# A graph-network stack: GpSimd waits for landed rows in front of every second group of gathers

## The chip, the cores and the metric

The kernel runs on one core of one Trainium2 chip. The metric is the device time of one execution in microseconds. Three timed runs of the kernel before gave a median of 3619.7 us (3617.65 to 3622.22). Engines are named as in the profile: PE is TensorE, DVE is VectorE, ACT is ScalarE, POOL is GpSimd, SP is SyncE, which here only issues DMAs.

## The reference

Four layers of a graph network run over 3125 nodes with 128 features and 53125 edges, sorted by target node. Each layer normalizes the node rows, applies a graph operation and adds the result to `x`. Two of the layers are attention layers, with three attention passes in all: the first layer (a graph attention with one score per edge) and the last one (two transformer convolutions with four heads, one after the other). Cut to what one transformer convolution computes:

```python
q, k, v = x @ Wq + bq, x @ Wk + bk, x @ Wv + bv      # per node, 4 heads of 32
e = ea @ We                                          # per edge, from its weight
kj, vj = k[src] + e, v[src] + e                      # rows gathered by source node
alpha = einsum('ehc,ehc->eh', q[dst], kj) / sqrt(32)
amax = segment_max(alpha, dst)
p = exp(alpha - amax[dst])
out = segment_sum(vj * p / segment_sum(p, dst)[dst], dst) + x @ Ws + bs
```

The first layer does the same with a score `leaky_relu(s_i[dst] + s_j[src])`. Between them lie a relational convolution (`proj[src, type]` summed by target) and two graph convolutions (`h[src]` with degree weights, summed by target): the three linear passes.

## The kernel before, in words

The edges are cut into tiles of 128, four tiles make a group (512 edges), eight groups a chunk; there are 104 groups in 13 chunks (`NG`, `NCH`). Each pass goes over all 104 groups once. Node tables are computed first, stored to HBM, and the rows of the source nodes come back by indirect DMAs that GpSimd issues: one for each tile, 128 rows, four for each group. A row of the first attention pass is 132 floats wide (table `gat_rows`), one of the two later passes 256 floats, key and value side by side (`key_value_rows`). These are the gathers of line 532. The linear passes have gathers of their own, of 128 floats a row (line 549).

The gathered rows lie in a ring in on-chip memory: 24 slots of one group in the first attention pass, 15 in the two later ones (`RSLOTS`). Slot `s % slots` has a semaphore `gathered[...]` of its own, which the four gathers of a group raise by 64 in all when they have landed; `landed(k, s)` is its value once group `s` of pass `k` is there.

An attention pass is a pipeline in steps, one group a step, written out by hand for each engine with semaphores:

- SP loads for each group the query rows of the four windows of target nodes (`query_window`, four slots, so about three groups ahead), and for each pair of groups a row of target places.
- ScalarE builds one-hot matrices from the places; TensorE multiplies them with the window, which spreads the queries over the edges (tile QX).
- VectorE waits for the rows of group `s` to have landed (`products(s)`; in the first pass `scores(c)` waits for the eight groups of a chunk), multiplies queries and keys, and sums them by head.
- Once a chunk, scores go through a chain of small steps between VectorE and TensorE that finds the maximum of each target node, and ScalarE takes exponentials.
- Twelve groups behind (`LAG`), VectorE makes the messages of a group from the value rows (`messages`, which raises `msg_ready`), TensorE sums them by target into NU and the denominators into MTB, and VectorE adds both to the sums kept on chip (`add_sums`, `sums_transposed` and `extra_sums_transposed`, through the helper of line 834).

What sets the order around the change: GpSimd's program is a plain list. In an attention pass it goes through the groups in order (`attention_gathers`). From group `slots` on it waits, in front of the four gathers of a group, until the messages of the group that was in the slot before are done (`msg_ready`); there are also two single waits inside a pass, for a region of the ring that something else used before. It waits for nothing else. All DMAs of GpSimd go to one software queue, q0 in the profile; the DMAs of SP go to q1. The DMA engines serve both.

Of the kernel before, what the change touches and what calls it, by code (L numbers as in the profile page):

```python
# [31 lines left out]
def gnn_stack_kernel(nc, A, out):  # L32
# [50 lines left out]
    with ctx:  # L83
# [5 lines left out]
        def sem(name):  # L89
            return ctx.enter_context(nc.semaphore(name))  # L90
# [180 lines left out]
        gathered = [sem(f"gathered{g}") for g in range(max(RSLOTS))]  # L271
# [12 lines left out]
        for n in range(8):  # L284
            slots = min(NSLOT, 4096 // (TABW[n] * GROUPS[n][0]))
# [51 lines left out]
        def in_slot(s, ring_size):  # L337
            return s // ring_size + 1

        def landed(k, s):  # L340
            slot = s % RSLOTS[k]
            before = sum(-(-(NG - slot) // RSLOTS[j]) for j in range(k) if slot < RSLOTS[j])
            return 16 * TPG * (before + in_slot(s, RSLOTS[k]))

        def rows_of(a, s):
            rows = ring[:, 0:RSLOTS[a["k"]] * TPG * a["width"]].rearrange("p (t w) -> p t w", w=a["width"])
            at = TPG * ((s + FIRST_SLOT[a["k"]]) % RSLOTS[a["k"]])
            return rows[:, at:at + TPG, :]
# [145 lines left out]
        def _(pool):  # L494
# [23 lines left out]
            def attention_gathers(n, a):  # L518

                for slot in range(NSLOT):  # L520
                    pool.wait_ge(S[f"tstored{slot}"], TOTAL[n][slot])
                slots = RSLOTS[a["k"]]
                for s in range(NG):
                    if a["k"] == 0 and s == slots - FIRST_SLOT[0]:
                        pool.wait_ge(S["prep_done"], 1)
                    if a["k"] and s == at_stage // (TPG * a["width"]):
                        for slot in range(NSLOT):
                            pool.wait_ge(S[f"tstored{slot}"], TOTAL[n + 1][slot])
                    if s >= slots:
                        pool.wait_ge(S["msg_ready"], att_base(a) + s - slots + 1)  # L530
                    for t in range(TPG):
                        pool.indirect_dma_start(  # L532
                            out=rows_of(a, s)[:, t, :], out_offset=None, in_=a["table"],
                            in_offset=bass.IndirectOffsetOnAxis(ap=srcI[:, TPG * s + t:TPG * s + t + 1].bitcast(u32), axis=0)
                        ).then_inc(gathered[s % slots], 16)
# [35 lines left out]

            pool.wait_ge(S["idx_ready"], 1)
            attention_gathers(0, ATT[0])
            pool.wait_ge(S["fin_psum"], NBK)
            pool.memset(numS[:, 0:NV], 0.0).then_inc(S["zeroed"], 1)
# [5 lines left out]
            pool.wait_ge(S["hT_all"], 2 * NCHK)  # L581
            pool.memset(numS[:, 0:NV], 0.0).then_inc(S["zeroed"], 1)
            attention_gathers(KV[0], ATT[1])
            edge_parts(0)
            pool.wait_ge(S["ext_psum"], 2)
            pool.memset(extS[:, 0:NV], 0.0).then_inc(S["ext_zeroed"], 1)
            pool.wait_ge(S["fin_psum"], 4 * NBK)
            pool.memset(numS[:, 0:NV], 0.0).then_inc(S["zeroed"], 1)
            attention_gathers(KV[1], ATT[2])
            edge_parts(1)  # L590

# [1080 lines left out]
```

## Time and profile before

| | |
|---|---|
| timed runs, median of 3 | 3619.7 us |
| the profiled execution: span from first to last instruction, the only time it has | 4373.3 us |
| PE busy | 2772.5 us, 63% of the span |
| POOL busy | 2378.9 us, 54% |
| DVE busy | 2080.3 us, 48% |
| ACT busy | 1555.8 us, 36% |
| granted TensorE clock, mean | 0.771 of full speed |
| q0 (gathers) | 211.77 MB, 18.5% of the DMA engines' time |
| q1 (windows, places, tables) | 143.69 MB, 12.7% |

The profile is one execution with the hardware profiler on. A row of the waits names an engine and a line, who ended its idle time, and then the total, the number and the longest of these waits in us; "remote" stands for an end that belongs to no instruction in the profile, "issue" for idle time in which the engine waited for nothing that the profile shows. In the timeline a row gives the start, the busy time, the engine, the line and the operation with the tiles that it writes and reads, and in brackets the idle time ahead of it and who ended it. The attention passes take, by the first and last gather, 93.4 to 798.7 us, 2799.0 to 3498.3 us and 3587.9 to 4287.1 us of the span.

### The profile page before, as it was taken

Reading aid. Unit: us, or ns where it says so; the run is one execution under the profiler, and the core shown is the slowest. Engines: PE = TensorE matmul, PEld = TensorE weight load, DVE = VectorE, ACT = ScalarE, POOL = GpSimd, SP = SyncE. Lnnn points to the kernel's source line nnn. Section 1 sums busy time; section 2 is a strip of 40 time slices with the busy share of each in tenths; the row PEclk is TensorE's granted clock in tenths of the full one; section 3 lists DMA queues with packets and bytes.
Section 4 is the critical chain, followed back from the end, with each engine's and each line's share of the span. In section 5 each row is a group of like instructions: output and inputs, shape, how many; then the busy total and the mean of one; then the engine's idle time right before and its main releaser. Section 6 shows DMA issues by size and latency. Waiting matters only on the chain.

```text
span 4373.3 us, 52346 instructions
## 1 busy us (share of the span) xinstructions
PE 2772.5 (63%) x15364; PEld 2066.4 (47%) x15364; DVE 2080.3 (48%) x4427; ACT 1555.8 (36%) x3919; POOL 2378.9 (54%) x2449
## 2 busy tenths in 40 slices
PE   3168777882333356787767777547677673666667
PEld 2056555642232343555535555335555553555555
DVE  5034334542222245565545666335556562555557
ACT  2044444540000033333343333234445422454443
POOL 1745555116666636666466665345666634666663
PEclk9986667885555567898878899567778785888777
DMA  4322222131111112222122221344555525455551
GB/s 87 69 56 60 59 58 61 27 126 49 46 47 48 45 54 53 52 54 53 39 74 53 53 54 39 94 129 136 143 145 142 142 65 138 134 147 144 140 140 42
DMA packets 351657, 360.74 MB, mean 82 GB/s; under 512 B 125199, under 2 KB 274390, under 8 KB 351382
## 3 DMA queue, kind: packets, MB, share of 16 engines
q0 software_dynamic: 89600, 211.77, 18.5%
q1 hardware_dynamic: 255638, 143.69, 12.7%
q10 hardware_dynamic: 6148, 1.93, 0.3%
q8 instruction: 139, 2.28, 0.2%
q14 instruction: 132, 1.07, 0.1%
HBM read 327.08 MB, written 30.26 MB: 82 GB/s over the span
## 4 chain that ended last, share of the span: by engine, by line
PE 39%; another core or an unknown queue 23%; DVE 16%; issue 14%; ACT 3%; SPq 2%; DMA 1%; DVEq 1%; ACTq 0%; POOL 0%; POOLq 0%
PE QX L1368 19%; PE NU L1368 12%; PE MTB L1368 6%; DVE sums_transposed L834 4%; DVE extra_sums_transposed L834 2%; DVE gathered_rows L834 2%; SPq L436 1%; DVE query_key_products L834 1%; DVE messages L834 1%; PE MID L1368 1%; DVE scan_scores L981 1%; DVE messages L1008 1%; ACT window_distance L698 1%; ACTq L601 0%
## 5 line engine op out<-in xcount | busy, mean ns | idle before, releaser
L532 POOL DMA_INDIRECT gathered_rows<-key_value_rows,src_index x832 | 841.2, 1011 | 614.6 <-DVE messages L834 330.7
L834 DVE TENSOR_TENSOR sums_transposed<-sums_transposed,NU 128x512 f32 x624 | 425.6, 682 | 1164.4 <-remote 804.9
L549 POOL DMA_INDIRECT gathered_rows<-gcn_rows,src_index x720 | 682.9, 949 | 472.7 <-issue 195.4
L1368 PE MATMUL NU<-gathered_rows 128*128 128x128 f32 x2496 | 451.8, 318 | 492.9 <-DVE sums_transposed L834 369.3
L1368 PEld LDWEIGHTS NU<-gathered_rows 128*128 128x128 f32 x2496 | 416.7, 226 | 533.6 <-DVE sums_transposed L834 397.5
L532 POOL DMA_INDIRECT gathered_rows<-gat_rows,src_index x416 | 397.6, 956 | 391.8 <-DVE messages L1008 192.7
L1368 PE MATMUL MTB<-edge_node_onehot,edge_factors 128*8 128x128 f32 (+1 forms) x2496 | 461.2, 317 | 220.8 <-DVE extra_sums_transposed L834 189.6
L549 POOL DMA_INDIRECT gathered_rows<-relation_rows,src_relation_index x416 | 397.1, 955 | 209.9 <-issue 120.1
L1368 PE MATMUL NU<-edge_node_onehot,messages 128*128 128x128 f32 x2496 | 491.7, 328 | 28.2 <-issue 27.9
L794 ACT ACTIVATE gathered_rows<-iota_window,dst_in_window_by_edge 128x128 f32<-128x128 f32 x832 | 265.1, 389 | 613.0 <-remote 422.3
L1368 PEld LDWEIGHTS NU<-edge_node_onehot,messages 128*128 128x128 f32 x2496 | 444.7, 238 | 49.2 <-issue 38.3
L729 ACT ACTIVATE edge_node_onehot<-iota_window,dst_in_window_by_edge 128x128 f32<-128x128 f32 x1248 | 394.8, 387 | 140.1 <-remote 111.7
L1368 PEld LDWEIGHTS MTB<-edge_node_onehot,edge_factors 128*8 128x8 f32 (+1 forms) x2496 | 225.8, 101 | 374.4 <-DVE extra_sums_transposed L834 208.5
L1368 PE MATMUL QX<-query_window,gathered_rows 128*128 128x384 bf16 x1120 | 251.5, 373 | 142.4 <-DVE gathered_rows L834 81.8
L1368 PE MATMUL QX<-query_window,node_edge_onehot 128*128 128x132 f32 (+1 forms) x1248 | 209.0, 309 | 194.7 <-issue 133.8
L834 DVE TENSOR_TENSOR extra_sums_transposed<-extra_sums_transposed,MTB 8x512 f32 (+1 forms) x312 | 209.8, 673 | 232.4 <-remote 157.4
L698 ACT ACTIVATE window_distance<-dst_in_window_row,minus_partition 128x512 bf16<-128x512 bf16 x312 | 224.1, 718 | 254.3 <-issue 91.5
L1368 PEld LDWEIGHTS QX<-query_window,node_edge_onehot 128*128 128x128 f32 x1248 | 184.8, 226 | 226.4 <-issue 222.0
L709 ACT COPY query_edge_term<-QX 128x16 f32<-128x16 f32 x208 | 37.9, 182 | 707.7 <-DVE query_key_products L834 614.5
L1368 PE MATMUL QX<-query_window,relation_weights 128*128 128x132 f32 x832 | 185.7, 393 | 124.7 <-issue 68.8
L1368 PE MATMUL NU<-start_penalty,zero_weights 128*128 128x384 bf16 x624 | 241.3, 387 | 3.7 <-issue 3.7
L649 ACT ACTIVATE inverse_deviation<-window_distance,epsilon 128x5 f32<-128x5 f32 (+2 forms) x24 | 7.1, 298 | 649.9 <-DVE window_distance L880 649.9
(294 smaller groups left out, 4378.0 us busy)
## 6 DMA issues: line engine op xcount, KB each, us to landing
query_window<-query_rows SPq DMA_DIRECT2D x832, 66.0 KB
dst_in_window_row<-dst_in_window SPq DMA_DIRECT2D x156, 256.0 KB
gathered_rows<-key_value_rows,src_index POOLq DMA_INDIRECT x832
relation_rows<-gathered_rows SPq DMA_DIRECT2D x25, 512.0 KB
gathered_rows<-gcn_rows,src_index POOLq DMA_INDIRECT x720
dst_in_window_row<-src_place_and_block SPq DMA_DIRECT2D x28, 256.0 KB
gathered_rows<-gat_rows,src_index POOLq DMA_INDIRECT x416
query_window<-gat_target_scores SPq DMA_DIRECT2D x416, 2.0 KB
```

The lines of the kernel that those rows point to most:

```text
L436: sp.dma_start(qwin[:, s % QS, t, 0:a["ww"]].bitcast(u8), win[ds(bases[t], P * row)].rearrange("(p w) -> p w", w=row)).then_inc(qwin_in[s ...
L532: pool.indirect_dma_start(out=rows_of(a, s)[:, t, :], out_offset=None, in_=a["table"], in_offset=bass.IndirectOffsetOnAxis(ap=srcI[:, TPG ...
L549: pool.indirect_dma_start(out=linear_rows(p["k"], k)[:, t, :], out_offset=None, in_=p["table"], in_offset=bass.IndirectOffsetOnAxis(ap=p[" ...
L649: act.activation(rstd[:, s:e], mv[:, s:e, 1], ACT.Sqrt, bias=eps_t[:]).then_inc(S["sqrt_done"], 1)
L698: own.step(act.activation(STa[:, s % 2, :], drow_sb[:, half, q:q + TPG * P], ACT.Square, bias=neg_iota_p[:]))
L709: act.copy(qwe[:, s // GPC % 2, :, TPG * g:TPG * (g + 1)].rearrange("p h t -> p t h"), QX[s % 2][:, :, D:D + HEADS]).then_inc(S["qwe_kept" ...
L729: last = act.activation(to[:, t, :], iota_j[:], ACT.Square, bias=dstP[:, TPG * s + t:TPG * s + t + 1], scale=-1.0)
L794: last = act.activation(to[:, t, :], iota_j[:], ACT.Square, bias=dstP[:, TPG * k + t:TPG * k + t + 1], scale=-1.0)
L834: return dve.tensor_tensor(o, x, y, op)
L981: d.step(dve.tensor_reduce(alphax[:, :, TPG * g:TPG * g + TPG].rearrange("p h t -> p t h"), prod[:, s % 2, :].rearrange("p (t h d) -> p t ...
L1008: last = dve.tensor_scalar(msg[:, s % 2, t, :], v[:, t - t0, 0, :], pe8[:, s // GPC % 2, 0, at + t:at + t + 1], None, ALU.mult)
L1368: return pe.matmul(o, l, r, start=start, stop=stop)
```

## The change

Two lines are added in `attention_gathers`. In front of the gathers of every even group but the first, GpSimd waits until all four gathers of the group before, the odd one, have landed. The wait is on the semaphore and the value on which VectorE waits for these rows. It holds in all three attention passes; the linear passes have another function and are not touched. Nothing is removed, and no instruction changes its place on any engine.

```diff
                     if s >= slots:
                         pool.wait_ge(S["msg_ready"], att_base(a) + s - slots + 1)
+                    if s and s % 2 == 0:
+                        pool.wait_ge(gathered[(s - 1) % slots], landed(a["k"], s - 1))
                     for t in range(TPG):
                         pool.indirect_dma_start(
```

## Rows read from the trace of the kernel before

**Rows 1.** Head of the profile's page: the span

```profile
span 4373.3 us, 52346 instructions
```

**Rows 2.** The chain that ended last, share of the span by engine

```profile
PE 39%; another core or an unknown queue 23%; DVE 16%; issue 14%; ACT 3%; SPq 2%; DMA 1%; DVEq 1%; ACTq 0%; POOL 0%; POOLq 0%
```

**Rows 3.** Waits of the whole span: us in total, times, longest us

```profile
DVE sums_transposed L834 <- remote: 804.9, 128, 22.5
...
POOL gathered_rows L532 <- DVE messages L834: 330.7, 87, 42.4
...
POOL gathered_rows L549 <- remote: 202.7, 83, 5.8
POOL gathered_rows L532 <- DVE messages L1008: 192.7, 43, 31.8
...
POOL gathered_rows L549 <- PE NU L1368: 32.5, 18, 2.1
```

**Rows 4.** Timeline around 3105 us, PE and DVE: start, busy us, instruction

```profile
3101.59 0.27 PE L1368 MATMUL NU<-edge_node_onehot,messages 128*128 128x128 f32 x1 [1.07 <-issue]
...
3105.96 0.69 DVE L834 TENSOR_TENSOR sums_transposed<-sums_transposed,NU 128x512 f32 x1 [8.88 <-remote]
```

**Rows 5.** Busy time of one chunk: window, length, PE, PEld, DVE, ACT, POOL, clock, DMA

```profile
3056.46:3109.29 52.83, 36.12 (x223) 28.83 (x222) 29.63 (x68) 25.83 (x68) 33.13 (x32) 0.76 0.50 141
```

**Rows 6.** Groups by line, line 532: count, busy us, mean ns, idle before

```profile
L532 POOL DMA_INDIRECT gathered_rows<-key_value_rows,src_index x832 | 841.2, 1011 | 614.6 <-DVE messages L834 330.7
...
L532 POOL DMA_INDIRECT gathered_rows<-gat_rows,src_index x416 | 397.6, 956 | 391.8 <-DVE messages L1008 192.7
```

**Rows 7.** Timeline of POOL, two gathers in a row and a pause

```profile
3157.26 0.95 POOL L532 DMA_INDIRECT gathered_rows<-key_value_rows,src_index  x1 [0.30 <-issue]
3161.79 0.94 POOL L532 DMA_INDIRECT gathered_rows<-key_value_rows,src_index  x1 [3.58 <-DVE messages L834]
```

**Rows 8.** Timeline of DVE: products at a chunk's first and fifth step

```profile
3107.49 0.67 DVE L834 TENSOR_TENSOR query_key_products<-QX,gathered_rows 128x512 f32<-128x512 f32 x1
...
3128.57 0.67 DVE L834 TENSOR_TENSOR query_key_products<-QX,gathered_rows 128x512 f32<-128x512 f32 x1
```

**Rows 9.** Last gather; q0 packets, MB, share in 3139.36:3139.76, 3139.76:3142.20, 3159.80:3160.00

```profile
3137.41 0.95 POOL L532 DMA_INDIRECT gathered_rows<-key_value_rows,src_index  x1 [0.30 <-issue]
...
q0 software_dynamic: 30, 0.06, 39.8%
...
q0 software_dynamic: 1, 0.00, 0.0%
...
q0 software_dynamic: 2, 0.00, 5.2%
```

**Rows 10.** First pass: a last gather, and q0 in 400.38:400.88

```profile
398.43 0.94 POOL L532 DMA_INDIRECT gathered_rows<-gat_rows,src_index  x1 [0.30 <-issue]
...
q0 software_dynamic: 14, 0.00, 1.6%
```

**Rows 11.** DMA issues: count, KB each, median us to landing

```profile
query_key_products<-in_L_gnn_W_dram ACTq DMA_DIRECT2D x4, 64.0 KB, 6.6
```

**Rows 12.** Timeline of POOL: first gather behind the filled ring, each attention pass

```profile
246.43 1.22 POOL L532 DMA_INDIRECT gathered_rows<-gat_rows,src_index  x1 [31.85 <-DVE messages L1008]
...
2916.19 0.95 POOL L532 DMA_INDIRECT gathered_rows<-key_value_rows,src_index  x1 [42.36 <-DVE messages L834]
...
3700.57 0.95 POOL L532 DMA_INDIRECT gathered_rows<-key_value_rows,src_index  x1 [37.81 <-DVE messages L834]
```

**Rows 13.** Waits of PE for query windows

```profile
PE QX L1368 <- DMA query_window<-query_rows: 76.4, 16, 11.5
...
PE QX L1368 <- DMA query_window<-gat_target_scores: 67.5, 9, 12.6
```

**Rows 14.** Busy time around one group's matmuls, columns as in rows 5

```profile
562.20:568.30 6.10, 6.10 (x27) 4.70 (x27) 2.26 (x10) 1.44 (x3) 2.83 (x3) 0.50 0.15 26
577.10:580.40 3.30, 3.30 (x28) 2.73 (x27) 1.29 (x5) 3.18 (x10) 2.55 (x3) 1.00 0.24 51
```

## Prediction, made before the changed kernel ran

> **What bounds the kernel now.** I read four views in this order: the head of the page with the chain, the table of waits, the two engines GpSimd and VectorE on the timeline, and the DMA queues.
>
> The first thing to see is that the profiled execution is not the timed one. Its span is 4373.3 us [rows 1], with nothing around it that the page shows; the timed median is 3619.7 us, so 753.6 us of the span are missing in the timed runs. The chain [rows 2] gives GpSimd 0% and 23% to "another core or an unknown queue". On one core there is no other core: these are waits whose end the profile could not put to an instruction. The table of waits [rows 3] has one such group of 804.9 us, VectorE in front of the sums. An example [rows 4]: the last matmul into NU is recorded at 3101.59, and VectorE starts at 3105.96 after 8.88 us of idle time that no instruction ended. I take such waits to belong to the profiled execution, because their size is that of the missing time. That is a reading, and it decides the forecast.
>
> While VectorE stands still, GpSimd gets no free slot, and its own waits pile up: 330.7 + 192.7 us on VectorE's messages in the attention passes, 202.7 + 32.5 us in the linear passes [rows 3]. Taken from the span these four leave 4373.3 - 758.6 = 3614.7 us, which is the timed median within 0.2%. In other words, a kernel in which GpSimd issues its gathers without pause inside each pass lasts as long as the timed one does. Not all four can go (112 us of them are the starts of passes, below), so some other idle time has to go in their place; the match is good to about a hundred microseconds and no better.
>
> The rates say the same. A chunk of 8 groups takes 52.83 us in the profile [rows 5]. GpSimd's share of it: a gather of key-value rows is 1.011 us on the mean [rows 6] and the next starts 0.30 us later [rows 7], so a group of four is 5.24 us and a chunk 42.0 us; with gat rows (0.956 us) 5.02 and 40.2 us. VectorE works 29.63 us in the chunk [rows 5]; the four steps that carry the chunk's chain of scores take 3128.57 - 3107.49 = 21.1 us [rows 8], and four more at its mean work of 29.63 / 8 = 3.7 us make 35.9 us. TensorE is busy 36.12 us [rows 5] at a mixed clock. GpSimd is the slowest of the three, by some 6 us in a chunk, once the unexplained waits are out. So I hold GpSimd's gathers to set the pace of the timed attention passes.
>
> **The change part by part.** It removes nothing and moves nothing; it adds 51 waits to each of three passes (s = 2, 4, ..., 102), 153 in all. Queued behind each are the four gathers of the even group, and behind these all later ones; VectorE's products (or the scores of the first pass) wait for them, and TensorE and ScalarE for VectorE. SP's loads of query windows are on another queue and go on.
>
> What does a wait last? The trace shows no instruction of before that waits for a gather, so I bound it. The software queue q0 carries only gathers. In one pause of GpSimd [rows 9] the last gather ends at 3137.41 + 0.95 = 3138.36, q0 still moves 30 packets between 1.0 and 1.4 us later and a single one after that. In the other [rows 7, 9] the gather ends at 3158.21 and the last two packets fall 1.6 to 1.8 us later. Gat rows are half as wide: after an end at 399.37 the last 14 packets fall 1.0 to 1.5 us later [rows 10]. The increment has to reach GpSimd behind the last packet. I take 1.8 us for key-value rows and 1.5 us for gat rows, the late ends of these rows. The first gather behind the wait starts some tenths after its release, as any gather does after the one before (0.30 us), and I let these two cancel. From below the price is nothing, where GpSimd has time to spare, or less than nothing if the pause helps another transfer (a rival). From above, the only landings that the trace names are weight loads of 64 KB, 6.6 us from issue [rows 11]; less the 0.95 us of a gather's own time that is 5.65 us, or 723 us for 128 waits. I stay with the rows of q0, since they are of the same transfers.
>
> The Trainium skill ("DMA: Bandwidth & Descriptors", section on the anatomy of one DMA on the SWDGE path) puts a gather's fixed cost at about 2.0 us, nearly all of it the way back of the write's receipt, plus its bytes at 436 GB/s. For 128 KB that is an estimate of 2.3 us from issue, 1.35 us after the instruction's end, and 1.2 us with gat rows; the sum below would be 167 us by it. The packets at 1.4 us and later say that the real wait is longer than that.
>
> How many of the 153 are on the path? A pass starts by filling its slots, 15 groups (24 in the first pass), and then GpSimd waits for the first message anyway: 31.85, 42.36 and 37.81 us [rows 12]. The waits for s = 2 to 14 cost 7 x 1.8 = 12.6 us, and for s = 2 to 22 in the first pass 11 x 1.5 = 16.5 us; both fit into those pauses. If that cover is gone in the timed runs, 42 us come on top. Left are s = 16 to 102, 44 in each key-value pass, and s = 24 to 102, 40 in the first.
>
> The sum: 88 x 1.8 + 40 x 1.5 = 158.4 + 60.0 = 218.4 us. On the timed median that is 3619.7 + 218 = 3838 us, 6.0% slower. On the profiled span it would be 4592 us at most: there a chunk with four waits (42.0 + 7.2 = 49.2 us) still fits into 52.8 us, so the profile of the changed kernel may grow by far less than the timed runs, and must not be taken as the answer.
>
> **The rivals.**
> Hidden: the timed attention passes run at the profile's 52.8 us a chunk, and the missing 753.6 us come from elsewhere. Then GpSimd has 10.8 us to spare in a chunk, the waits cost 7.2, and the time stays at 3620 us. For it speaks the chain; against it, that the rest of the kernel would have to lose all that time.
> Half hidden: VectorE's chain of scores holds the timed chunk at some 46 us, between 42.0 and 49.2. Then 3.2 of 7.2 us show, 97 of 218: 3717 us.
> Faster: gathers and query windows share the DMA engines, and a pause lets windows land earlier. TensorE waited 76.4 + 67.5 us for windows [rows 13]; if all of that were real and went, 3476 us. It decides only where TensorE, not GpSimd, sets the pace, and only from the point where the gain on windows is above the 1.8 us of each wait. Windows are issued three groups ahead, so I see little to win; half of the larger term, 38 us, gives 3582 us. The skill's same page (queues, rings and completion order) says that a DMA engine takes turns between queues packet by packet; by that rule a window does not stand behind all outstanding gathers, and this rival shrinks further; no row here shows the order inside a DMA engine.
> Slower still: with GpSimd at 49.2 / 8 = 6.15 us a group, TensorE idles more, and its clock may be granted at 1.2 GHz for longer. One group's matmuls take 6.10 us at that level and 3.30 us at 2.4 GHz [rows 14]. Then TensorE's chain adds to the pace, and the chunk goes back to about 52.5 us: 3.3 us more in each of some 36 chunks, 3957 us.
>
> **How the numbers follow.** The forecast has 0.62, half hidden 0.15, slower still 0.10, hidden 0.08, faster 0.05. A measurement of this kernel can tell 0.2% (7 us) from no change; so faster 0.05, same 0.08, slower 0.87. The predicted time is 3838 us. The likeliest case alone spans 3783 us (the early ends [rows 9, 10], 88 x 1.4 + 40 x 1.0 = 163 us) to 3880 us (all 153 waits on the path, 102 x 1.8 + 51 x 1.5 = 260 us). For eight in ten I go down to 3690 us, which takes in half hidden, and up to 3930 us, which leaves out the hidden and faster cases and the far half of the clock's.
>
> **What would show it.** In the profile of the changed kernel GpSimd's group of gathers at the changed line should have some 150 new pauses of about 2.1 us in front of every second group, with a releaser that is a DMA or unnamed, and fewer and shorter waits on VectorE's messages; q0 should be empty at the end of each. VectorE's wait in front of the products should grow. Gather times themselves (0.95 us) should not move, nor the linear passes. If the timed runs stay within 7 us, the reading of the unexplained waits is wrong. If the pauses last 1.2 or 2.5 us, the price is.

## The result, and the profile after

The changed kernel takes 3963.3 us, the median of 4 runs (3958.12 to 3968.31), against 3619.72 before: a ratio of 1.0957 [1.0938, 1.0976], 343.6 us slower. The forecast was 3838 us (+218.4) with a range up to 3930; the direction was right, the time lies above the range.

The head of the page of the changed kernel and its chain answer to [rows 1, 2]:

```profile
span 3956.1 us, 52475 instructions
...
POOL 38%; PE 25%; issue 17%; DMA 12%; DVE 6%; ACT 1%; ACTq 1%; DVEq 0%; POOLq 0%; SPq 0%
```

The span is now the timed run's length, and GpSimd, at 0% in [rows 2], holds 38% of the chain; with 12% for the DMAs that it waits for, the two have half of it. The profiled execution of before was 417 us longer than that of the slower kernel. A second profile of the unchanged kernel, the run before_again below, has the span 3625.5 us, and all comparisons of traces here are made with that one.

The waits of the changed kernel (us in total, times, longest) answer to [rows 3]:

```profile
DVE sums_transposed L836 <- PE NU L1370: 683.4, 269, 5.4
...
DVE query_key_products L836 <- DMA gathered_rows<-key_value_rows,src_index: 449.0, 144, 6.6
...
POOL gathered_rows L534 <- DMA gathered_rows<-key_value_rows,src_index: 268.3, 101, 4.0
...
POOL gathered_rows L534 <- DMA gathered_rows<-gat_rows,src_index: 127.5, 49, 9.2
```

Here are the new waits: 101 in front of key-value gathers and 49 in front of gat gathers, 2.66 and 2.60 us on the mean. The 804.9 us of VectorE without a releaser are gone; its wait for the sums ends at TensorE, as it does in before_again. GpSimd's gather line by itself (idle time before it by releaser, and below who waited for it) shows that a free slot is not what it waits for any more:

```profile
  issue: 340.1, 1083
  DMA gathered_rows<-key_value_rows,src_index: 268.3, 101
  DMA gathered_rows<-gat_rows,src_index: 127.5, 49
...
  DVE messages L1010: 8.2, 13
...
  POOL gathered_rows L534: 398.8, 151
```

The two groups of gathers (count, busy us, mean ns, idle before) of the changed kernel, and then of before_again, answer to [rows 6]:

```profile
L534 POOL DMA_INDIRECT gathered_rows<-key_value_rows,src_index x832 | 832.9, 1001 | 557.0 <-DMA gathered_rows<-key_value_rows,src_index 268.3
...
L534 POOL DMA_INDIRECT gathered_rows<-gat_rows,src_index x416 | 400.7, 963 | 325.5 <-DMA gathered_rows<-gat_rows,src_index 127.5
```

```profile
L532 POOL DMA_INDIRECT gathered_rows<-key_value_rows,src_index x832 | 859.4, 1033 | 313.5 <-issue 250.9 <-DMA key_value_rows<-gathered_rows 56.3 <-DVE messages L834 6.4
...
L532 POOL DMA_INDIRECT gathered_rows<-gat_rows,src_index x416 | 405.2, 974 | 208.6 <-issue 124.0 <-DMA gat_target_scores<-gathered_rows 82.1 <-DVE messages L1008 2.4
```

These rows account for the loss. The 151 waits for gathers (one more than the two rows of DMA releasers hold) last 398.8 us; a gather that waits for nothing starts 0.30 us after the one before, so 398.8 - 151 x 0.30 = 353.5 us are new. The gathers themselves became shorter, by 859.4 + 405.2 - 832.9 - 400.7 = 31.0 us. What is left, 322.5 us, is within 9 us of the difference of the two spans, 3956.1 - 3625.5 = 330.6 us. All idle time in front of these gathers, whoever is named as its releaser, grew by 557.0 + 325.5 - 313.5 - 208.6 = 360.4 us, and less 31.0 us that is 329.4 us, the difference of the spans within 2 us. (The spans differ by less than the medians because the execution of before_again, 3627.55 us, was 12 us slower than the median of its series.) No other engine has to be asked: GpSimd sets the pace, and what it loses the kernel loses. Why the sum is 125 us above the forecast is the question of the runs that follow.

One place shows a part of it. GpSimd and VectorE of the changed kernel on the timeline (start, busy us, instruction, idle before and its releaser), at the end of an odd group:

```profile
2712.32 0.95 POOL L534 DMA_INDIRECT gathered_rows<-key_value_rows,src_index  x1 [0.30 <-issue]
2715.84 1.19 POOL L534 DMA_INDIRECT gathered_rows<-key_value_rows,src_index  x1 [2.57 <-DMA gathered_rows<-key_value_rows,src_index]
...
2715.19 0.69 DVE L836 TENSOR_TENSOR query_key_products<-QX,gathered_rows 128x512 f32<-128x512 f32 x1 [0.69 <-DMA gathered_rows<-key_value_rows,src_index]
```

Both engines wait for the same semaphore and value. VectorE starts at 2715.19, GpSimd 0.65 us later.

### The profile page after: what moved, and what is told of

It reads as the page before. It is cut to its first block, busy times and chain, and to the rows that moved or that the text cites. A ratio compares the mean times of both kernels' runs of the same rounds, so it can differ in the third digit from the quotient of the medians.

```text
span 3956.1 us, 52475 instructions
## 1 busy us (share of the span) xinstructions
PE 2706.0 (68%) x15364; PEld 2068.4 (52%) x15364; DVE 2085.9 (53%) x4427; ACT 1556.5 (39%) x3919; POOL 2375.4 (60%) x2449
## 4 chain that ended last, share of the span: by engine, by line
POOL 38%; PE 25%; issue 17%; DMA 12%; DVE 6%; ACT 1%; ACTq 1%; DVEq 0%; POOLq 0%; SPq 0%
POOL gathered_rows L534 26%; PE QX L1370 16%; POOL gathered_rows L551 12%; DMA gathered_rows<-key_value_rows,src_index 8%; PE NU L1370 6%; DMA gathered_rows<-gat_rows,src_index 3%; PE MTB L1370 2%; DVE gathered_rows L836 1%; DVE sums_transposed L836 1%; ACTq L603 1%; DMA gathered_rows<-gcn_rows 0%; DVE messages L1010 0%; DVE messages L836 0%; DVE x_rows L836 0%; PE MID L1403 0%
## 5 line engine op out<-in xcount | busy, mean ns | idle before, releaser
L534 POOL DMA_INDIRECT gathered_rows<-key_value_rows,src_index x832 | 832.9, 1001 | 557.0 <-DMA gathered_rows<-key_value_rows,src_index 268.3
L1370 PE MATMUL NU<-gathered_rows 128*128 128x128 f32 x2496 | 492.4, 336 | 347.4 <-DMA gathered_rows<-relation_rows,src_relation_index 272.0
L1370 PEld LDWEIGHTS NU<-gathered_rows 128*128 128x128 f32 x2496 | 450.2, 241 | 399.3 <-issue 331.9
L534 POOL DMA_INDIRECT gathered_rows<-gat_rows,src_index x416 | 400.7, 963 | 325.5 <-DMA gathered_rows<-gat_rows,src_index 127.5
L1370 PE MATMUL NU<-edge_node_onehot,messages 128*128 128x128 f32 x2496 | 483.2, 327 | 12.3 <-DVE messages L836 11.7
L1370 PE MATMUL MTB<-edge_node_onehot,edge_factors 128*8 128x128 f32 (+1 forms) x2496 | 426.7, 299 | 10.2 <-DVE extra_sums_transposed L836 10.2
L836 DVE TENSOR_TENSOR query_key_products<-QX,gathered_rows 128x512 f32<-128x512 f32 x208 | 143.0, 687 | 489.3 <-DMA gathered_rows<-key_value_rows,src_index 449.0
L1370 PEld LDWEIGHTS MTB<-edge_node_onehot,edge_factors 128*8 128x8 f32 (+1 forms) x2496 | 215.9, 97 | 140.8 <-issue 34.8
L1370 PE MATMUL QX<-query_window,gathered_rows 128*128 128x384 bf16 x1120 | 219.3, 347 | 93.0 <-DVE gathered_rows L836 93.0
L1370 PE MATMUL QX<-query_window,relation_weights 128*128 128x132 f32 x832 | 170.2, 368 | 121.4 <-ACT query_edge_term L711 112.5
```

Source lines behind the costliest of these rows:

```text
L534: pool.indirect_dma_start(out=rows_of(a, s)[:, t, :], out_offset=None, in_=a["table"], in_offset=bass.IndirectOffsetOnAxis(ap=srcI[:, TPG ...
L836: return dve.tensor_tensor(o, x, y, op)
L1370: return pe.matmul(o, l, r, start=start, stop=stop)
```

## The experiments

All differences are to the median of before on the same chip in the same series, 3618.48 us for e1_prefill to e4_one_wait and 3615.62 us for before_again and for e5_third_gather to e7_first_pass_only. The cuts of code show what each run changes in the changed kernel.

**Before again** (before_again). The kernel before, unchanged, profiled once more.

> The kernel before, unchanged, profiled once more. Theory A: the long waits without an owner belong to the one profiled execution of before and not to the kernel; the span is near the timed 3620 us, and GpSimd runs through each attention pass without a pause behind the filled ring. Rival G: under the profiler gathers without pauses always bring them, and the span is again near 4370 us.

Measured: 3627.55 us. The head of its page and its chain, and then what ended GpSimd's idle time in the view of its gathers (us, times):

```profile
span 3625.5 us, 52346 instructions
...
PE 40%; POOL 27%; issue 12%; DVE 10%; DMA 6%; ACT 3%; SPq 1%; ACTq 1%; DVEq 0%; POOLq 0%
```

```profile
  issue: 374.9, 1217
...
  DVE messages L834: 6.4, 21
  DVE messages L1008: 2.4, 8
```

The 753.6 us belonged to that one profiled execution; what slowed it is not shown. GpSimd's waits for messages, 330.7 + 192.7 us in [rows 3], are 8.8 us here, none above the usual 0.30 us: GpSimd issues its gathers without a pause from the first to the last of a pass, and the pauses of 31.85, 42.36 and 37.81 us [rows 12] do not exist. The chain names TensorE more often than GpSimd here, so it does not by itself show who sets the pace; the gathers without a pause do.

**Only the waits while the ring fills** (e1_prefill, 25 of the 153).

```diff
-                    if s and s % 2 == 0:
+                    if s and s % 2 == 0 and s < slots:
```

> The new wait only in front of those even groups that still fill the ring (s below the number of slots): 7 waits in each key-value pass, 11 in the first, 25 in all. Theory A, no cover: in the timed runs GpSimd has no pause behind the filled ring, so these waits are paid like the others, 25 x about 2.1 us = 50 us, 3620 + 50 = 3670 us. Rival B, cover: the pauses of 32 to 42 us behind the filled ring that the trace of before shows are real, the waits fit into them, and the time stays within 7 us of 3620 us.

Measured: 3683.87 us, ratio 1.0172 [1.0150, 1.0195], +65.4 us. The forecast had put these at nothing, and at 42 us if their cover was gone. The waits of this kernel:

```profile
POOL gathered_rows L534 <- DMA gathered_rows<-key_value_rows,src_index: 39.9, 14, 4.8
...
POOL gathered_rows L534 <- DMA gathered_rows<-gat_rows,src_index: 32.5, 11, 9.3
```

39.9 + 32.5 - 25 x 0.30 = 64.9 us: all of it arrives in the time. A wait there is 2.9 us on the mean, 2.6 us without the usual 0.30, more than the forecast's 1.7 and the 2.1 of theory A, since the first ones of a pass are long (two are those of 4.8 and 9.3 us).

**Only the waits after that** (e2_steady, 128 of the 153).

```diff
-                    if s and s % 2 == 0:
+                    if s >= slots and s % 2 == 0:
```

> The new wait only from group slots on: 44 in each key-value pass, 40 in the first, 128 in all. Theory A (every wait is paid, and one with a second wait beside it costs the 1.8 or 1.6 us to the landing and 0.74 us from there to the next gather, less the usual 0.30 us): 128 x 2.2 = 282 us, about 3902 us, some 50 to 60 us under the changed kernel. Rival B (cover): 3963 us, the same as the changed kernel. The forecast's price of 1.8 and 1.5 us would give 3838 us.

Measured: 3899.39 us, ratio 1.0769 [1.0734, 1.0803], +280.9 us. With the run before it the parts add up: 65.4 + 280.9 = 346.3 against 343.6 us. But 280.9 is also 62.5 us above the 218.4 that the forecast gave to exactly these waits.

**A wait that is already fulfilled** (e3_two_back). The wait stands where it did, for the group before the last one.

```diff
-                        pool.wait_ge(gathered[(s - 1) % slots], landed(a["k"], s - 1))
+                        pool.wait_ge(gathered[(s - 2) % slots], landed(a["k"], s - 2))
```

> The wait stands at the same 153 places but is for the even group two before, whose last gather was issued a whole group (5 us) earlier and has landed. Theory A: what is paid is the time to the landing and the way from it; a wait that is already over costs little, at most the extra semaphore instruction: 3620 to 3630 us. Rival C: the pair of waits itself delays the gather behind it by about 0.45 us wherever it stands, landed or not: 128 x 0.45 = 58 us, 3678 us. The profile should show the long waits without an owner again, since the gathers run without a pause as in before.

Measured: 3626.27 us, ratio 1.0026 [1.0012, 1.0040], +7.8 us or 0.05 us a wait. Even that is too much for a fulfilled wait, since one of the 153 was not fulfilled: near the start of the first pass GpSimd still stands for 6.8 us. The wait as an instruction is nearly free; the price is the time until the data is there. One thing that was expected did not come: the long waits without an owner are not in this profile, whose span is 3622.6 us, although the gathers run without a pause.

**One wait at each place** (e4_one_wait). In the changed kernel 128 of the even groups have two semaphores ahead of one gather: the freed slot and the landed rows. Here the wait for messages moves to the odd group before and asks there for both groups' slots, so that the even group waits for the rows alone.

```diff
-                    if s >= slots:
-                        pool.wait_ge(S["msg_ready"], att_base(a) + s - slots + 1)
+                    if s % 2 and s + 1 >= slots:
+                        pool.wait_ge(S["msg_ready"], att_base(a) + s + 1 - slots + 1)
```

> The changed kernel with the wait on messages taken from every even group: the odd group ahead of it waits for one message more, which covers both. Each even group then has one wait, that for the landed rows. Theory A: the gather starts 0.26 us behind the landing instead of 0.74 us, 128 x 0.48 = 61 us less than the changed kernel, about 3902 us. Rival D: the 0.74 us are the time that a landing needs to be seen, and have nothing to do with the second wait: 3963 us.

Measured: 3899.59 us, ratio 1.0775 [1.0754, 1.0796], 63.7 us less than the changed kernel (62.5 us if each is taken against the before of its own series), though all 153 waits for rows are there. The head of its page, its waits for rows, and an end of an odd group on the timeline as above (GpSimd, then VectorE):

```profile
span 3896.1 us, 52347 instructions
```

```profile
POOL gathered_rows L534 <- DMA gathered_rows<-key_value_rows,src_index: 227.7, 102, 4.7
POOL gathered_rows L534 <- DMA gathered_rows<-gat_rows,src_index: 120.3, 51, 9.0
```

```profile
2698.17 0.94 POOL L534 DMA_INDIRECT gathered_rows<-key_value_rows,src_index  x1 [0.30 <-issue]
2701.13 0.94 POOL L534 DMA_INDIRECT gathered_rows<-key_value_rows,src_index  x1 [2.02 <-DMA gathered_rows<-key_value_rows,src_index]
...
2700.97 0.69 DVE L836 TENSOR_TENSOR query_key_products<-QX,gathered_rows 128x512 f32<-128x512 f32 x1 [0.73 <-DMA gathered_rows<-key_value_rows,src_index]
```

VectorE starts 2.80 us after the start of the last gather (2.87 in the changed kernel), so the landing is the same; over all places of the key-value passes at which VectorE waits for it, some 50 in each kernel, the median is 2.86 us here and 2.87 us in the changed kernel. GpSimd now follows VectorE after 0.16 us instead of 0.65. The difference, 0.49 us at 128 places, is 62.7 us: the 63.7 measured. The changed kernel shows the same by itself. While the ring fills, only the semaphore of the landed rows stands in front of an even group, and there GpSimd follows VectorE as closely as here (the changed kernel, in the first key-value pass):

```profile
2523.81 0.96 POOL L534 DMA_INDIRECT gathered_rows<-key_value_rows,src_index  x1 [2.10 <-DMA gathered_rows<-key_value_rows,src_index]
...
2523.64 0.69 DVE L836 TENSOR_TENSOR query_key_products<-QX,gathered_rows 128x512 f32<-128x512 f32 x1 [0.88 <-DMA gathered_rows<-key_value_rows,src_index]
```

That a second semaphore at the place, though already fulfilled in all but a few cases, costs half a microsecond behind a landing is thereby shown. The trace also shows what it adds. The changed kernel executes 52475 instructions and this one 52347, 128 fewer, one for each place with two semaphores. They stand at the added line, on GpSimd's sequencer (POOLq, the part that reads the program and waits); the view of that line in the changed kernel:

```profile
L532 POOLq EVENT_SEMAPHORE  x129: 17/17/17, 147.8 to 3862.6; - x129
```

In e4_one_wait there is one of them. At the place shown from the changed kernel this instruction is recorded at 2715.1 us, when VectorE starts too, and the gather follows 0.7 us later. So the wait for the landed rows is an instruction of its own where a second semaphore stands, and the gather comes behind it. In e3_two_back the same 129 instructions are executed and the pause ahead of the gather stays at 0.30 us, so the half microsecond is due only where the landing ends the wait. What GpSimd does in the 0.7 us is only argued. The Trainium skill ("Perfetto Trace Analysis", the section on a DMA instruction on the SWDGE path) describes an instruction that is decoded and pushed into the engine's wait queue before its semaphores are there; a gather that already stands there could start sooner than one that is still to be decoded. The 0.16 us against 0.65 us fit this, and no run here looks into the queue.

**The wait two gathers later** (e5_third_gather). The third gather of the even group waits instead of the first, so two are issued while the odd group lands.

```diff
-                    if s and s % 2 == 0:
-                        pool.wait_ge(gathered[(s - 1) % slots], landed(a["k"], s - 1))
                     for t in range(TPG):
+                        if s and s % 2 == 0 and t == 2:
+                            pool.wait_ge(gathered[(s - 1) % slots], landed(a["k"], s - 1))
```

> The same 153 waits for the same rows, but two gathers later: in front of the third gather of every even group instead of the first. Theory A (what is paid is the landing, 1.6 to 1.8 us behind the last gather, and the way from it to the next one): the two gathers that now go ahead take 2.5 us, the landing is over by then, and nearly nothing is left: 3619 to 3630 us. Rival E (GpSimd pays for any wait on rows that it has just asked for, or for gathers that start on an empty queue): a good part of the 344 us stays, above 3700 us.

Measured: 3635.12 us, ratio 1.0059 [1.0039, 1.0079], +19.5 us, 5 us above the range of theory A and far below rival E. The view of its gathers:

```profile
  DMA gathered_rows<-key_value_rows,src_index: 21.7, 28
  DMA gathered_rows<-gat_rows,src_index: 7.3, 4
```

Two gathers take 2 x (0.95 + 0.30) = 2.5 us, and in most groups the rows are there by then. Of the 153 waits 32 are left, and 21.7 + 7.3 - 32 x 0.30 = 19.4 us is the whole loss. The longest of them, 5.9 us, is near the start of the first pass.

**A wait in front of every group** (e6_every_group, 309 instead of 153).

```diff
-                    if s and s % 2 == 0:
+                    if s:
```

> The wait in front of every group but the first, 103 a pass, 309 in all, each for the group just ahead. Theory A (GpSimd sets the pace and nothing else comes in): 309 x 344 / 153 = 694 us on top of 3619, about 4310 us. Rival F (a second engine is near the pace, so that the cost bends upward, or the emptier queues make the landing shorter, so that it bends downward): more than 4370 or less than 4250 us.

Measured: 4383.99 us, ratio 1.2139 [1.2104, 1.2174], +768.4 us; the theory, which gave each of the 309 waits the price of the 153, had 694. The number came out as the rival's, whose bound was 4370, and the theory was short by 74 us. The waits, and then two successive ones on the timeline with what SP issued in between:

```profile
POOL gathered_rows L534 <- DMA gathered_rows<-key_value_rows,src_index: 609.4, 206, 4.0
...
POOL gathered_rows L534 <- DMA gathered_rows<-gat_rows,src_index: 258.7, 98, 13.8
```

```profile
2992.36 1.20 POOL L534 DMA_INDIRECT gathered_rows<-key_value_rows,src_index  x1 [2.51 <-DMA gathered_rows<-key_value_rows,src_index]
...
3000.73 1.20 POOL L534 DMA_INDIRECT gathered_rows<-key_value_rows,src_index  x1 [3.42 <-DMA gathered_rows<-key_value_rows,src_index]
...
2994.74 3.95 SPq L436 DMA_DIRECT2D query_window<-query_rows  x8
```

The waits are longer, 2.96 us on the mean for key-value rows, and again all on GpSimd: 609.4 + 258.7 - 304 x 0.30 = 776.9 us. The pauses alternate: some 2.5 us, as in the changed kernel, where an even group waits for an odd one, and some 3.4 us where an odd group waits for an even one. The second kind is new here, and SP's loads of query windows are issued in such a stretch. The DMA queues in the two pauses (packets, MB, share of the DMA engines), from the end of the last gather to the start of the next, 2989.85 to 2992.36 and then 2997.31 to 3000.73:

```profile
q0 software_dynamic: 48, 0.13, 18.5%
...
q1 hardware_dynamic: 1080, 0.51, 55.4%
q0 software_dynamic: 114, 0.30, 23.6%
```

In the short pause only the gathers move, in the long one SP's loads move beside them and more than twice as many packets of the gathers are still to come. Over the key-value passes behind the filled ring the last packet of q0 ends 1.45 us after the last gather in the median of the short pauses and 2.33 us in that of the long ones; these 0.88 us are nearly all of the 0.95 us by which the medians of the pauses differ. In the first pass, whose window loads are of 2.0 KB and not of 66.0 KB, the pauses do not alternate (2.38 and 2.40 us in the median). So the rows land later beside the window loads; that the loads are the reason fits all of this, and no run took them away.

**Only the first pass** (e7_first_pass_only, 51 waits).

```diff
-                    if s and s % 2 == 0:
+                    if s and s % 2 == 0 and a["k"] == 0:
```

> The new wait in the first attention pass alone, 51 waits for rows of 132 floats. Theory A: its 51 pauses in the trace of the changed kernel are 132.4 us in all, less 51 x 0.30 us: 117 us, 3736 us, so that the two key-value passes have the remaining 227 us, about as much for each. The forecast had 60 us for this pass, 3680 us.

Measured: 3732.68 us, ratio 1.0327 [1.0308, 1.0346], +117.1 us, the theory's 117; the forecast's term for this pass was 60. The view of its gathers:

```profile
  DMA gathered_rows<-gat_rows,src_index: 122.1, 47
...
  DVE messages L1010: 14.4, 17
```

122.1 - 47 x 0.30 = 108 us of it are read in the first row; the other four waits stand under the messages, the second semaphore of their place, and 14.4 - 17 x 0.30 = 9.3 us bring the sum to 117. They are 11 uncovered waits and 40 with the second semaphore.

## Why the prediction was right in direction and wrong in size

**What bounds the kernel: right.** GpSimd's gathers set the pace of the timed attention passes, and the 753.6 us belonged to the profiled execution; before_again shows both. From 2500 to 2900 us there (the window shown under the rivals) 311.04 us of gathers and the usual 0.30 us ahead of each of the 293 make 399 of 400 us, so GpSimd has no time to spare.

**The first miss: the cover of the waits while the ring fills.** The step "both fit into those pauses" put 25 waits at nothing. The pauses [rows 12] were GpSimd standing behind a VectorE that stood still, in the very execution whose extra time the forecast had just set aside. Rows that are explained by a disturbance cannot serve as cover. The price named for the case without cover, 42 us, was also low: 65.4 us.

**The second miss: the start behind the landing.** "I let these two cancel" set the time from the release to the next gather equal to the usual 0.30 us. With one semaphore the gather starts 0.16 us behind VectorE, with two 0.65 us: 0.49 us at 128 places, 63.7 us measured. The prediction did not ask what else waits in front of the same gather, though the wait for messages stands in the line above the new one.

**The landing: right in sum.** The waits after the filled ring without their second semaphore cost 280.9 - 63.7 = 217.2 us, forecast 218.4. That is closer than its terms deserve, and in part luck. With the waits of e1_prefill taken from those of e4_one_wait, a key-value wait is (227.7 - 39.9) / 88 - 0.30 = 1.83 us against 1.8. A gat wait was sized too small: e1_prefill and e7_first_pass_only together show that the first pass alone costs 117 us, and less its 11 first waits (32.5 - 3.3 = 29) and 40 x 0.49 = 20 us some 68 us remain, 1.7 each against 1.5; by the subtraction used for the key-value wait it is (120.3 - 32.5) / 40 - 0.30 = 1.90 us. The key-value gathers, shorter by 859.4 - 832.9 = 26.5 us in the changed kernel, give back more than that. Some 20 us of this belong to the change, since the four other runs in which GpSimd waits little in these passes (e1_prefill, e3_two_back, e5_third_gather, e7_first_pass_only) have 851.1 to 853.7 us.

The sum of the forecast and the two misses, 218.4 + 65.4 + 63.7 = 347.5 us, is the measured 343.6 within 4 us. So the 125 us between forecast and result are these two terms, one put at nothing and one cancelled.

**The price by the Trainium skill's figure: too low.** By the Trainium skill ("DMA: Bandwidth & Descriptors", anatomy of one DMA on the SWDGE path) the estimate was 2.3 us from issue for 128 KB, and a sum of 167 us. In the trace the engine that starts first behind the landing, VectorE, does so 2.80 and 2.87 us after the gather's start, and the sum that answers to the 167 is 217 us. The rows of q0 [rows 9, 10] were the better source.

**The signs.** As forecast: 150 pauses with a DMA as releaser, hardly any waits on messages (8.2 us), linear passes that stayed as they were, a longer wait of VectorE in front of the products (449.0 us, 174.8 in before_again). Missed: their length, 2.6 us instead of 2.1; "if the pauses last 1.2 or 2.5 us, the price is" wrong was the sign that came. The 0.95 us of a gather did hold (the median is 946 ns in before_again and in the changed kernel), while the mean fell from 1033 to 1001 ns.

**The rivals.** Hidden, half hidden and faster did not happen. "Slower still" has the right number, 3957 us, for a wrong reason. Busy time from 2500 to 2900 us, inside a key-value pass in both kernels (window, length, PE, PEld, DVE, ACT, POOL, clock, DMA share, GB/s), first before_again, then the changed kernel:

```profile
2500.00:2900.00 400.00, 305.64 (x2053) 250.17 (x2054) 275.11 (x628) 239.12 (x618) 311.04 (x293) 0.86 0.61 170
```

```profile
2500.00:2900.00 400.00, 269.76 (x1641) 220.59 (x1640) 222.97 (x510) 196.29 (x501) 247.70 (x249) 0.79 0.52 147
```

The granted clock does fall, from 0.86 to 0.79. But TensorE is busy for less of the time, GpSimd hardly ever waits for what comes behind it (8.2 us on messages), and its pauses account for the loss without the clock.

## What to carry to other kernels

Where the engine that sets the pace waits for its own transfers, as GpSimd did here, the whole time from the last issue to the restart is lost at each wait; two more issues placed ahead of the wait took that from 343.6 to 19.5 us. Before pricing a wait, list the other semaphores at the same place, since a second one cost as much here as a quarter of the landing. And when a profiled execution is longer than the timed runs, no idle time in it counts as cover until a second profile shows the same.

## What the runs showed of the hardware

Two things were not expected. One landing restarts GpSimd 0.16 us behind VectorE where it is the only semaphore in front of the gather, and 0.65 us behind it where a second one stands there too, though GpSimd hardly ever waits for that one (8.2 us in all); behind a second semaphore the wait is an instruction of its own (129 in the changed kernel, one with a single semaphore at each place), and where both are fulfilled it costs 0.05 us at most. And the unchanged kernel can be profiled with a span of 4373.3 or of 3625.5 us, with waits of up to 22.5 us [rows 3] in the longer one that end at no instruction, while its timed runs lie within 0.6% of each other (3607.72 to 3627.55 us).
